# Order of four VectorE instructions per unit in the streams of a top-k sorting network

## The chip, the cores and the metric

The kernel runs on one core of one Trainium2 chip. The metric is the device time of one execution in microseconds (us); lower is better. Five engines work side by side: TensorE (PE), VectorE (DVE), ScalarE (ACT), GpSimd (POOL) and SyncE (SP, which issues DMAs). They meet only at semaphores.

## The reference

Two graph convolutions over 625 nodes of 768 features come first, then a mixture of 16 experts, of which each takes, for every token, the top half of its features:

```python
pe = softmax(posembed @ pos_w + pos_b, axis=-1)
y = mlp(hidden, sg_w, su_w, sd_w)
for i in range(16):
    gate_feature = hidden * pe[i] @ gate_w + gate_b
    gate_weight, gate_idx = top_k(gate_feature, 384)     # of 768, sorted
    gate_weight = softmax(gate_weight, axis=-1)
    gathered = take_along_axis(hidden, gate_idx, axis=-1)
    y = y + mlp(gathered * gate_weight, eg_w[i], eu_w[i], ed_w[i])
```

A layer norm and two dense layers close the program. So each of the 625 tokens needs, for each of the 16 experts, its 384 largest gate features in order (the keys) and the hidden values that belong to them (the payloads).

## The kernel before

The program runs `prepare`, two graph layers, `experts` and `output`. The change lies in `experts`, which takes most of the span. There 125 partitions hold 5 tokens each, and a sorting network of 55 stages (`STAGES`, line 85) orders all tokens at once. One turn of the loop is one expert (16 turns); the network of expert i runs beside the matrix products of expert i-1, which PE, ACT and POOL do between their parts of the network.

A stage is cut into units (`UNITS`, line 110; 93 per turn). In the 28 stages ahead of stage `APART` each stage has two units, which compare different halves of the keys and don't depend on each other within the stage: these are the streams, units 0 to 55. A unit u goes through these steps:

- ACT: `seed(i, u)` (line 1318, the copy is L1327) copies the first operands of the comparison into a bank of PSUM, the mask of u. There are `NMASK` = 3 banks, so u takes the bank of u-3 and waits (line 1326) until `pays_done` says that u-3 is done with it. It also waits for the maxima and minima of the units it reads.
- DVE: `larger_keys` (line 1396, L1402), the maximum of seed and second operand, written over the keys; it waits for `seeded` and for `mask_made` of the units up to u-2.
- DVE: `smaller_keys` (line 1404, L1411), the minimum; it reads what the maximum read, overwrites an operand of it, and waits for `maxed` of its own unit.
- PE: matmuls with a negated identity (L1112) subtract the larger keys from the seed in the mask bank, so that it is nonzero where a pair was swapped. They wait for `minned`.
- ACT: `copy_pays` (line 1329, L1341) and POOL: `add_pays` (line 1196, L1203) keep what the payload's first side was, each for a share of the columns; both wait for the payloads of the units up to u-2.
- DVE: `first_pays` (line 1413, L1436; L1423 in stage 0), a predicated copy: the first move of the payloads. It waits for the mask, for ACT's copy and for POOL's sum.
- DVE: `second_pays` (line 1438, L1453; L1444 in stage 0), the second move, from what was kept. It waits for `moved` of its first move and raises `pays_done`. POOL's `take_pays` (line 1205, L1210) makes the other share.

Each engine's program is written out in order by loops over u; nothing is scheduled by a planner. In the streams DVE goes, in iteration u, through unit u's keys and through the moves of older units: the second move of u-2 and the first move of u-1 (`sort`, lines 1463 to 1471). ACT's loop (line 1350) goes seed of u+1, copy of u, then the products' work that is due. From unit 56 on DVE goes maximum, minimum, first move of u-1, second move of u-1.

The iteration of the streams before:

```python
larger_keys(i, u)
if u > 1:
    second_pays(i, u - 2)
smaller_keys(i, u)
first_pays(i, u - 1)
```

Of the kernel before, what the change touches and what calls it, by code (L numbers as in the profile page):

```python
# [154 lines left out]
def part_of(view, part, parts):  # L155

    if parts == 1:
        return view
    dim = next(d for d in range(1, len(view.shape)) if view.shape[d] > 1)
    cut = (view.shape[dim] + 1) // 2  # L160
    return view[(slice(None),) * dim + (slice(0, cut) if part == 0 else slice(cut, view.shape[dim]),)]
# [175 lines left out]
def settle(engine, waits_over):  # L337

    engine.sem_inc(waits_over, 1)
# [445 lines left out]
def experts(nc, ffn, chunks, ident, neg_ident, ones, pe_t, h_tok, h_feat, y_tok, gate_w, gate_b, gate_loaded,  # L785
            m1_loaded):
    with ExitStack() as ctx:
# [90 lines left out]
        def compared(u):  # L878

            s = UNITS[u][0]  # L880
            return [part_in_banks(side, u) for side in pair((feat if s == 0 else key)[:, :], key_top[:, :], STAGES[s])]

        def results(u):

            s = UNITS[u][0]
            if s == JOIN:
                larger, smaller = joined(key_top[:, :])
                return part_in_banks(larger, u), fewer(smaller, u)
            larger, smaller = [part_in_banks(side, u) for side in pair(key[:, :], key_top[:, :], STAGES[s])]
            return larger, None if s == FLIP else smaller  # L890

        def payloads(u):

            s = UNITS[u][0]
            first, second = [part_in_banks(side, u) for side in pair(pay[:, :], pay_top, STAGES[s])]
            if s != JOIN:
                return first, second, first, second
            larger, smaller = joined(pay_top)
            return first, second, part_in_banks(larger, u), fewer(smaller, u)

        def pay_was(u):

            s, part, _ = UNITS[u]
            home = (u % 2) * (NT * KTOP // 2) if s < JOIN else part * (NT * KTOP // 4)
            return shaped_like(pay_side[:, home:NT * KTOP], payloads(u)[0])
# [4 lines left out]
        def seed_of(u):  # L910


            side, bank = compared(u)[0], mask_bank(u)
            dims = list(side.shape[1:])
            if columns(side) <= BANK or len(dims) == 1:
                return shaped_like(bank, side)
            if dims[0] % 2 == 0:
                rows = bank.rearrange("p (n q) -> p n q", n=dims[0])[:, :, 0:math.prod(dims[1:])]
                return rows if len(dims) == 2 else rows.rearrange("p n (m x) -> p n m x", x=dims[2])
            if len(dims) == 3 and dims[0] == 1 and dims[2] // GRP * 16 <= BANK:  # L920
                rows = bank.rearrange("p (n m q) -> p n m q", n=1, q=dims[2] // GRP * 16)
                return rows[:, :, 0:dims[1], 0:dims[2]]
            return shaped_like(bank, side)
# [16 lines left out]
        def mask_of(u):  # L940
            return seed_of(u).bitcast(I32)
# [452 lines left out]
        @block.vector  # L1394
        def _(dve):
            def larger_keys(i, u):
                s, part, _ = UNITS[u]
                dve.wait_ge(seeded, i * NU + (u + 1))
                if s > 0 and (part == 0 or s < APART):
                    dve.wait_ge(mask_made, i * NU + NEEDS[u])  # L1400
                    settle(dve, sort_waits)
                dve.tensor_tensor(results(u)[0], seed_of(u), compared(u)[1], ALU.max).then_inc(maxed, 1)  # L1402

            def smaller_keys(i, u):
                smaller, seed, second = results(u)[1], seed_of(u), compared(u)[1]
                if smaller is None:
                    return
                if UNITS[u][0] == JOIN:
                    seed, second = [side[:, 0:smaller.shape[1], :] for side in (seed, second)]
                dve.wait_ge(maxed, i * NU + (u + 1))  # L1410
                dve.tensor_tensor(smaller, seed, second, ALU.min).then_inc(minned, 1)  # L1411

            def first_pays(i, u):

                s, part, parts = UNITS[u]
                first, second, larger, _ = payloads(u)
                dve.wait_ge(mask_made, i * NU + (u + 1))
                settle(dve, sort_waits)
                if s == 0:
                    dve.wait_ge(pay_set, i * NSET + NSET)  # L1420
                    settle(dve, sort_waits)
                    row_b = part_of(pair(h_mixed, None, STAGES[0])[1], part, parts)
                    dve.copy_predicated(first, mask_of(u), row_b)  # L1423
                elif s == FLIP:
                    dve.wait_ge(pays_done, i * NU + FIRST[FLIP])
                    settle(dve, sort_waits)
                    dve.wait_ge(pays_taken, i * SUMS[NU] + SUMS[FIRST[FLIP]])
                    settle(dve, sort_waits)
                    dve.copy_predicated(larger, mask_of(u), second).then_inc(pays_done, 1)
                else:  # L1430
                    dve.wait_ge(pay_copied, i * MOVES[NU] + (MOVES[u] + 1))
                    settle(dve, sort_waits)
                    if SHARED[u]:
                        dve.wait_ge(pays_added, i * SUMS[NU] + (SUMS[u] + 1))
                        settle(dve, sort_waits)
                    dve.copy_predicated(larger, mask_of(u), second).then_inc(moved, 1)  # L1436

            def second_pays(i, u):
                s, part, parts = UNITS[u]
                first, second, _, smaller = payloads(u)  # L1440
                mask = mask_of(u)
                if s == 0:
                    row_a = part_of(pair(h_mixed, None, STAGES[0])[0], part, parts)
                    dve.copy_predicated(second, mask, row_a).then_inc(pays_done, 1)  # L1444
                elif s != FLIP:
                    was = pay_was(u)
                    if s == JOIN:
                        mask, was = mask[:, 0:smaller.shape[1], :], first[:, 0:smaller.shape[1], :]
                    elif SHARED[u]:
                        smaller, mask, was = [shares(side, u)[0] for side in (smaller, mask, was)]  # L1450
                    dve.wait_ge(moved, i * MOVES[NU] + (MOVES[u] + 1))
                    settle(dve, sort_waits)
                    dve.copy_predicated(smaller, mask, was).then_inc(pays_done, 1)  # L1453

            def top_key(i):
                dve.wait_ge(maxed, i * NU + NU)
                dve.tensor_scalar(neg_max[:, :], key_top[:, 0:NT], -1.0, None, ALU.mult).then_inc(max_ready, 1)

            def invert(e):
                dve.wait_ge(exp_ready, e * NT + NT)  # L1460
                dve.reciprocal(exp_sum[:, :], exp_sum[:, :]).then_inc(inv_ready, 1)

            def sort(i, last_one=False):
                for u in range(1, FIRST[APART]):
                    if u == WEIGH - 1 and not (isinstance(i, int) and i == 0):
                        invert(i - 1)
                    larger_keys(i, u)
                    if u > 1:
                        second_pays(i, u - 2)
                    smaller_keys(i, u)  # L1470
                    first_pays(i, u - 1)
                second_pays(i, FIRST[APART] - 2)
                for u in range(FIRST[APART], NU):
# [3 lines that stand above are left out]
                    if u == NU - 1:  # L1477
                        top_key(i)
                    second_pays(i, u - 1)
                if not last_one:  # L1480
                    larger_keys(i + 1, 0)
                    smaller_keys(i + 1, 0)
                first_pays(i, NU - 1)
                second_pays(i, NU - 1)

            larger_keys(0, 0)
            smaller_keys(0, 0)
            sort(0)
            with dve.Fori(1, NEXP - 1) as i:
                sort(i)  # L1490
            sort(NEXP - 1, last_one=True)
            invert(NEXP - 1)

# [119 lines left out]
```

## Time and profile before

| what | value |
|---|---|
| time of three runs | 7282.88, 7283.1, 7285.14 us; median 7283.1 us |
| profiled execution, its own time | 7276.05 us |
| its span, first to last instruction | 7274.2 us |
| mean granted TensorE clock | 0.929 of full speed |
| period of an ordinary turn, first key step to first key step | 358.4 us |
| streams of one turn (3073.8 to 3265.6 us) | 191.80 us |

The profile is one execution on the chip. A row in order of time gives the start in us from the span's start, the duration in us, the engine, the line, the operation and its operands, and in brackets the idle time ahead of it with what ended it. A row of a group gives the shape, the count, busy us and mean ns, and the idle time ahead with its releasers. A step is the difference of two starts. Starts lie closer than durations where one instruction begins before the one ahead has written its last result.

### The profile page before, as it was taken

What the parts mean: (1) busy time and instruction counts of PE and PEld (TensorE: products, weight loads), DVE (VectorE), ACT (ScalarE), POOL (GpSimd) and SP (SyncE); (2) the same over time, 40 slices, a digit from 0 to 9 for tenths busy, and PEclk for the clock granted to TensorE, in tenths of its full rate; (3) what the DMA queues carried; (4) which work ended last, traced back from release to release, by engine and by line L of the source; (5) the groups of instructions that cost most, each with busy time, mean ns of one, the idle gap of its engine ahead of it and who ended that gap; (6) DMA issues with size and microseconds to landing.
All of it is one profiled execution on the core that took longest, in us unless ns stands there. A gap on an engine that the chain in (4) does not pass through costs nothing. (4 is left out here: it accounts for less than half of the span.)

```text
span 7274.2 us, 76658 instructions
## 1 busy us (share of the span) xinstructions
PE 6098.4 (84%) x16985; PEld 3163.2 (43%) x16985; DVE 5469.2 (75%) x6633; ACT 2689.4 (37%) x4265; POOL 3557.8 (49%) x3592
## 2 busy tenths in 40 slices
PE   7989978888787878787878787878787878788888
PEld 5545544444343434343434343434343434344454
DVE  3011012989998989898989898989898989898760
ACT  0000000444444444444444444444444444444341
POOL 2333033546464646464646464646465555555540
PEclk9999999999999989898989898989898989898989
DMA  3365364000000000000000000000000000000101
GB/s 88 115 150 149 115 141 138 20 0 27 14 14 14 14 14 14 14 14 14 14 14 14 14 14 14 14 14 14 14 14 14 14 14 14 14 14 14 59 20 48
DMA packets 118220, 263.03 MB, mean 36 GB/s; under 512 B 39164, under 2 KB 49922, under 8 KB 117682
## 3 DMA queue, kind: packets, MB, share of 16 engines
q1 hardware_dynamic: 70322, 180.18, 7.0%
q0 software_dynamic: 47360, 77.17, 4.7%
q8 instruction: 156, 2.56, 0.2%
q14 instruction: 382, 3.13, 0.1%
HBM read 222.43 MB, written 34.58 MB: 35 GB/s over the span
## 5 line engine op out<-in xcount | busy, mean ns | idle before, releaser
L1112 PE MATMUL mask_ps<-key,neg_ident 125*125 125x480 f32 (+7 forms) x4128 | 1970.3, 599 | 648.2 <-DVE key L1411 644.8
L1210 POOL TENSOR_TENSOR pay<-pay_rest,pay 125x240 int32<-125x240 int32 (+6 forms) x1104 | 1044.8, 946 | 1360.1 <-DVE pay L1436 1355.5
L1327 ACT COPY mask_ps<-key 125x960 f32<-125x960 f32 (+7 forms) x1136 | 952.3, 838 | 1555.5 <-DVE pay L1453 1229.1
L1112 PEld LDWEIGHTS mask_ps<-key,neg_ident 125*125 125x125 f32 x4128 | 759.5, 198 | 1624.3 <-DVE key L1411 1120.2
L1436 DVE COPY_PREDICATED pay<-mask_ps,pay 125x480 f32<-125x480 int32 (+5 forms) x1104 | 1230.3, 1114 | 182.6 <-PE mask_ps L1112 114.0
L1203 POOL TENSOR_TENSOR pay_rest<-pay 125x240 int32<-125x240 int32 (+6 forms) x1104 | 1041.5, 943 | 438.8 <-DVE pay L1453 283.1
L1402 DVE TENSOR_TENSOR key<-mask_ps,key 125x480 f32<-125x480 f32 (+5 forms) x1104 | 1085.8, 983 | 53.0 <-PE mask_ps L1112 44.6
L1411 DVE TENSOR_TENSOR key<-mask_ps,key 125x480 f32<-125x480 f32 (+5 forms) x1104 | 1088.2, 986 | 8.3
L1112 PE MATMUL mask_ps<-key_top,neg_ident 125*125 125x480 f32 (+3 forms) x1472 | 625.5, 553 | 321.9 <-DVE key_top L1411 280.6
L1341 ACT COPY pay_rest<-pay 125x480 f32<-125x480 f32 (+6 forms) x1104 | 612.4, 555 | 466.3 <-POOL pay L1210 281.2
L1453 DVE COPY_PREDICATED pay<-mask_ps,pay_rest 125x480 f32<-125x480 int32 (+6 forms) x1104 | 739.3, 670 | 39.7
L1059 PE MATMUL slot_ps<-gate_w,xs 128*125 128x384 f32 x1920 | 746.2, 529 | 0.0
L1070 PE MATMUL slot_ps<-w_exp,hid 128*125 128x384 f32 x1920 | 718.2, 515 | 9.1 <-issue 9.1
L1046 PE MATMUL slot_ps<-u_feat,w_exp 128*128 128x312 f32 (+1 forms) x2304 | 677.3, 433 | 0.4 <-ACT u_feat L1263 0.4
L622 PE MATMUL ps_msg<-w_rel,h_feat 128*125 128x384 f32 x1920 | 619.7, 486 | 2.3 <-ACT h_feat L554 2.3
L1210 POOL TENSOR_TENSOR pay_rest<-pay_rest 125x480 int32<-125x480 int32 (+3 forms) x288 | 288.4, 1001 | 613.3 <-DVE pay_rest L1436 610.6
L723 POOL DMA_INDIRECT rows_a<-messages_dram,idx_now_a x200 | 242.9, 1214 | 647.4 <-DVE idx_now_a L760 599.8
L1046 PEld LDWEIGHTS slot_ps<-u_feat,w_exp 128*128 128x128 f32 x2304 | 447.2, 194 | 257.7 <-issue 122.8
L1112 PEld LDWEIGHTS mask_ps<-key_top,neg_ident 125*125 125x125 f32 x1472 | 271.2, 206 | 643.0 <-DVE key_top L1411 448.8
L1059 PEld LDWEIGHTS slot_ps<-gate_w,xs 128*125 128x125 f32 x1920 | 377.0, 203 | 351.5 <-issue 194.5
L1070 PEld LDWEIGHTS slot_ps<-w_exp,hid 128*125 128x125 f32 x1920 | 380.9, 199 | 317.0 <-issue 143.4
L633 DVE COPY y_out<-ps_msg 125x768 f32<-125x768 f32 x40 | 38.3, 958 | 612.0 <-PE ps_msg L622 612.0
(179 smaller groups left out, 5901.9 us busy)
## 6 DMA issues: line engine op xcount, KB each, us to landing
w_rel<-L_gnn_W SPq DMA_DIRECT2D x16, 2304.0 KB, 23.4
w_exp<-L_ffn_ed_w SPq DMA_DIRECT2D x16, 2304.0 KB, 8.4
messages_dram<-y_out SPq DMA_DIRECT2D x16, 1875.0 KB
w_exp<-L_ffn_eg_w SPq DMA_DIRECT2D x16, 1152.0 KB, 5.3
w_exp<-L_ffn_eu_w SPq DMA_DIRECT2D x16, 1152.0 KB, 8.4
root_w<-L_gnn_root SPq DMA_DIRECT2D x2, 2304.0 KB
w_exp<-L_ffn_sg_w SPq DMA_DIRECT2D x4, 1152.0 KB, 5.9
w_exp<-L_ffn_su_w SPq DMA_DIRECT2D x4, 1152.0 KB, 8.6
```

The source lines that it names most:

```text
L622: last = pe.matmul(slots[n % 2][0:TP, half, 0:HALF], h_feat[:, k, t * TP:(t + 1) * TP], w_rel[j][:, k, cols], start=(k == 0), stop=(k == K ...
L1046: last = pe.matmul(slots[bank][:, 0:count], weight(bank, k), ins[:, k, first:first + count], start=(k == 0), stop=(k == nk - 1))
L1059: last = pe.matmul(slot, xs[:, t % 2, k, :], gate_w[:, k, cols], start=False, stop=(k == KD - 1))
L1070: last = pe.matmul(slots[bank][0:TP, 0:HALF], hid[:, f, t * TP:(t + 1) * TP], down_w[:, f, half * HALF:(half + 1) * HALF], start=(f == 0), ...
L1112: last = pe.matmul(mask, neg_ident[0:TP, 0:TP], operand, start=False, stop=True, skip_group_check=True)
L1203: pool.tensor_tensor(shares(pay_was(u), u)[1].bitcast(I32), first, second, ALU.add).then_inc(pays_added, 1)
L1210: pool.tensor_tensor(second, shares(pay_was(u), u)[1].bitcast(I32), first, ALU.subtract).then_inc(pays_taken, 1)
L1327: act.copy(seed_of(u), compared(u)[0]).then_inc(seeded, 1)
L1402: dve.tensor_tensor(results(u)[0], seed_of(u), compared(u)[1], ALU.max).then_inc(maxed, 1)
L1411: dve.tensor_tensor(smaller, seed, second, ALU.min).then_inc(minned, 1)
L1436: dve.copy_predicated(larger, mask_of(u), second).then_inc(moved, 1)
L1453: dve.copy_predicated(smaller, mask, was).then_inc(pays_done, 1)
```

## The change

In the streams the minimum directly follows its maximum; the second move of unit u-2 and the first move of unit u-1 come behind it. Nothing else is touched: every instruction, every wait and every operand stays.

```diff
                     larger_keys(i, u)
+                    smaller_keys(i, u)
                     if u > 1:
                         second_pays(i, u - 2)
-                    smaller_keys(i, u)
                     first_pays(i, u - 1)
```

On DVE, this is the passage from a stage of 720 columns (125x16x3x15) to one of 960 (125x8x120) in the streams. L1402 is a maximum, L1411 its minimum, L1436 a first move, L1453 a second move:

```order
 L1402 TENSOR_TENSOR key<-mask_ps,key 125x16x3x15
+L1411 TENSOR_TENSOR key<-mask_ps,key 125x16x3x15
 L1453 COPY_PREDICATED pay<-mask_ps,pay_rest 125x8x30
-L1411 TENSOR_TENSOR key<-mask_ps,key 125x16x3x15
 L1436 COPY_PREDICATED pay<-mask_ps,pay 125x16x3x15
 L1402 TENSOR_TENSOR key<-mask_ps,key 125x8x120
+L1411 TENSOR_TENSOR key<-mask_ps,key 125x8x120
 L1453 COPY_PREDICATED pay<-mask_ps,pay_rest 125x8x3x15
-L1411 TENSOR_TENSOR key<-mask_ps,key 125x8x120
 L1436 COPY_PREDICATED pay<-mask_ps,pay 125x16x3x15
```

Each L1411 has moved up over one L1453; between a second move and the next maximum now stands one instruction, a first move, instead of two.

On ACT, at the same passage, the order is the same before and after. L1327 is a seed and L1341 a payload copy, and the semaphores that each waits for stand in brackets:

```order
L1327 COPY mask_ps<-key 125x16x45 [waits pays_done,minned,maxed]
L1341 COPY pay_rest<-pay 125x240 [waits pays_taken,pays_done]
L1327 COPY mask_ps<-key 125x16x45 [waits pays_done,minned,maxed]
L1341 COPY pay_rest<-pay 125x360 [waits pays_taken,pays_done]
L1327 COPY mask_ps<-key 125x8x120 [waits pays_done,minned,maxed]
L1341 COPY pay_rest<-pay 125x360 [waits pays_taken,pays_done]
```

Nothing moved here; what moved is the second move on DVE that raises `pays_done`, for which each of these seeds waits.

## Rows read from the trace of the kernel before

**Rows 1.** The page, busy us, share of the span and instructions of each engine.

```profile
PE 6098.4 (84%) x16985; PEld 3163.2 (43%) x16985; DVE 5469.2 (75%) x6633; ACT 2689.4 (37%) x4265; POOL 3557.8 (49%) x3592
```

**Rows 2.** Stretches: length, busy us of PE, PEld, DVE, ACT, POOL; clock; DMA.

```profile
6651.00:6874.00 223.00, 200.09 (x615) 117.09 (x616) 183.92 (x221) 94.23 (x168) 129.24 (x132) 0.93 0.11 38
3230.00:3240.00 10.00, 10.00 (x23) 5.00 (x23) 6.38 (x9) 3.51 (x5) 3.04 (x4) 0.73 0.01 2
3073.80:3265.60 191.80, 162.25 (x440) 81.89 (x441) 181.71 (x221) 89.04 (x151) 125.12 (x130) 0.93 0.04 13
```

**Rows 3.** DVE in order of time, one unit of the streams.

```profile
3171.58 1.13 DVE L1402 TENSOR_TENSOR key<-mask_ps,key 125x960 f32<-125x960 f32 x1
3172.64 0.75 DVE L1453 COPY_PREDICATED pay<-mask_ps,pay_rest 125x450 f32<-125x450 int32 x1
3173.27 1.13 DVE L1411 TENSOR_TENSOR key<-mask_ps,key 125x960 f32<-125x960 f32 x1
3174.32 1.37 DVE L1436 COPY_PREDICATED pay<-mask_ps,pay 125x900 f32<-125x900 int32 x1
3175.58 1.13 DVE L1402 TENSOR_TENSOR key<-mask_ps,key 125x960 f32<-125x960 f32 x1
```

**Rows 4.** ACT in order of time, the seed behind that second move.

```profile
3173.47 0.96 ACT L1327 COPY mask_ps<-key 125x960 f32<-125x960 f32 x1 [2.18 <-DVE pay L1453]
```

**Rows 5.** DVE in order of time, behind the streams: maximum and minimum of 960.

```profile
3050.73 1.16 DVE L1402 TENSOR_TENSOR key_top<-mask_ps,key_top 125x960 f32<-125x960 f32 x1
3051.92 1.16 DVE L1411 TENSOR_TENSOR key_top<-mask_ps,key_top 125x960 f32<-125x960 f32 x1
```

**Rows 6.** DVE in order of time, maxima of 480 and the instruction behind.

```profile
3063.61 0.64 DVE L1402 TENSOR_TENSOR key_top<-mask_ps,key_top 125x480 f32<-125x480 f32 x1
3064.28 0.66 DVE L1411 TENSOR_TENSOR key_top<-mask_ps,key_top 125x480 f32<-125x480 f32 x1
...
3125.07 0.64 DVE L1402 TENSOR_TENSOR key<-mask_ps,key 125x480 f32<-125x480 f32 x1
3125.63 0.68 DVE L1453 COPY_PREDICATED pay<-mask_ps,pay_rest 125x480 f32<-125x480 int32 x1
```

**Rows 7.** ACT and DVE, a seed and the maximum that waits for it.

```profile
3105.81 0.80 ACT L1327 COPY mask_ps<-key 125x720 f32<-125x720 f32 x1
...
3106.78 0.91 DVE L1402 TENSOR_TENSOR key<-mask_ps,key 125x720 f32<-125x720 f32 x1 [0.20 <-ACT mask_ps L1327]
```

**Rows 8.** DVE by line and shape, streams of one turn: first moves.

```profile
L1436 DVE COPY_PREDICATED pay<-mask_ps,pay 125x960 f32<-125x960 int32 x12 | 14.9, 1245 | 4.6 <-PE mask_ps L1112 2.4 <-ACT pay_rest L1341 1.0 <-POOL pay_rest L1203 0.7
...
L1436 DVE COPY_PREDICATED pay<-mask_ps,pay 125x720 f32<-125x720 int32 x10 | 10.2, 1017 | 3.6 <-PE mask_ps L1112 3.6
L1436 DVE COPY_PREDICATED pay<-mask_ps,pay 125x840 f32<-125x840 int32 x8 | 9.3, 1167 | 0.0
...
L1436 DVE COPY_PREDICATED pay<-mask_ps,pay 125x480 f32<-125x480 int32 x12 | 8.8, 730 | 1.2 <-POOL pay_rest L1203 1.2
...
L1436 DVE COPY_PREDICATED pay<-mask_ps,pay 125x900 f32<-125x900 int32 x6 | 7.5, 1250 | 0.0
...
L1436 DVE COPY_PREDICATED pay<-mask_ps,pay 125x930 f32<-125x930 int32 x4 | 5.4, 1344 | 0.2 <-issue 0.2
```

**Rows 9.** ACT by line and shape, the same stretch: seeds.

```profile
L1327 ACT COPY mask_ps<-key 125x960 f32<-125x960 f32 x13 | 12.5, 962 | 27.3 <-DVE pay L1453 19.8 <-DVE pay L1444 5.3 <-DVE key L1411 2.2
L1327 ACT COPY mask_ps<-key 125x720 f32<-125x720 f32 x10 | 7.7, 770 | 8.1 <-DVE pay L1453 8.1
L1327 ACT COPY mask_ps<-key 125x840 f32<-125x840 f32 x8 | 6.9, 868 | 10.8 <-DVE pay L1453 10.8
L1327 ACT COPY mask_ps<-key 125x480 f32<-125x480 f32 x12 | 6.8, 570 | 19.9 <-DVE pay L1453 16.7 <-DVE pay L1444 3.2
L1327 ACT COPY mask_ps<-key 125x900 f32<-125x900 f32 x6 | 5.5, 920 | 9.3 <-DVE pay L1453 9.3
```

**Rows 10.** DVE in order of time, the longest wait of the streams of that turn.

```profile
3237.79 0.96 DVE L1436 COPY_PREDICATED pay<-mask_ps,pay 125x720 f32<-125x720 int32 x1 [3.10 <-PE mask_ps L1112]
```

## Prediction

> **What bounds the kernel now.** I read the page first, then one turn of the expert loop by stretches, then VectorE (DVE) and ScalarE (ACT) in order of time. The page [rows 1] puts PE at 84% of the span and DVE at 75%, which decides nothing, since only the expert stage is touched. The streams of one turn (3073.8 to 3265.6) tell more [rows 2]: of 191.80 us DVE is busy 181.71, PE 162.25, POOL 125.12, ACT 89.04. DVE sets the pace there. The rows by shape [rows 8] hold nearly all of its idle time, 9.6 us a turn in front of the first moves (L1436): 4.6 us at the 960-column ones (PE 2.4, ACT 1.0, POOL 0.7), 3.6 at the 720 ones (PE), 1.2 at the 480 ones (POOL), 0.2 at the 930 ones. Then one unit in order of time [rows 3]: maximum, old second move, minimum, first move, next maximum, each starting about 0.1 us before the one ahead has ended.
>
> The last turn is another case [rows 2]: 223.00 us, DVE busy only 183.92, PE 200.09. There PE is nearer to being the bound.
>
> About 0.2% (15 us) is what a measurement of this kernel can tell from no change.
>
> **The change, part by part.** Nothing is added or removed. In each turn the units 2 to 55 (54 of them) get the minimum ahead of the second move of unit u-2; 54 x 16 = 864 places. PE, ACT, POOL and SP keep their order, and no DMA moves.
>
> *First term: the minimum now waits for the instruction just ahead of it.* The minimum waits on `maxed`, and so far the second move covered that. Ahead of a second move the 960-column maximum lasts from 3171.58 to the next start at 3172.64, a step of 1.06 [rows 3]. Where a minimum follows its maximum directly, in the later stages, the step is 3051.92 - 3050.73 = 1.19 [rows 5]. The same for 480 columns: 0.56 with a move behind, 0.67 with the minimum [rows 6]. So 0.13 and 0.11, taken as 0.12. The other two seams stay as they are: a minimum in front of a move, and a second move in front of an instruction that waits for nothing recent. 54 x 0.12 = 6.5 us a turn, all of it on DVE, which is the bound.
>
> The Trainium skill (VectorE: DVE Perf Modes, "The DRAIN you can't avoid") says that a chain of DVE instructions pays the emptying of the pipe whether or not a semaphore stands between them, "the semaphore costs nothing extra here". By that this term would be zero. The steps just named contradict it, so the sum keeps 0.12.
>
> *Second term: the seed comes later, and the next maximum waits for it.* This is the larger one. The mask has three banks. ACT's seed of unit u+1 (L1327) refills the bank of unit u-2, so it waits on `pays_done`, which the second move of u-2 raises. Before, two instructions lay between that move and the maximum of u+1: the minimum (about 1 us) and the first move of u-1. Now only the first move does. From the rows: a second move ends at 3172.64 + 0.75 = 3173.39 [rows 3] and the seed starts at 3173.47 [rows 4]: 0.08, taken as 0.09 for the rounding. A seed ends at 3105.81 + 0.80 = 3106.61 and the maximum that waits for it starts at 3106.78 [rows 7], 0.17 later. So seed plus 0.26 us must fit into the first move less its two overlaps with its neighbours, 0.12 and 0.11 [rows 3], taken as 0.22 together. The wait is 0.26 + seed - (first move - 0.22), if positive. Moves and seeds are read from their shapes [rows 8, 9]; which seed falls to which move follows from the shapes of the stages:
> - 480-column moves (0.73): ten seeds of 720 (0.77) wait 0.52 each, two of 960 (0.96) 0.71: 6.6 us.
> - 720-column moves (1.02): eight seeds of 840 (0.87) wait 0.33, two of 960 wait 0.42: 3.5.
> - 840-column moves (1.17): six seeds of 900 (0.92) wait 0.23, two of 960 wait 0.27: 1.9.
> - 900-column moves (1.25) six times 0.19 and 930-column moves (1.34) four times 0.10, with seeds of about 0.96: 1.5.
> - the twelve 960-column moves (1.25) have seeds of 480 (0.57): 0.83 fits into 1.03, no wait.
>
> Together 13.5 us a turn. Behind the waiting maximum stand its minimum, the next second move and so the next seed, in one ring: the waits add up and none is made good in a later unit. Who waits for that: PE for the minimum, POOL's add of the next unit for the second move. ACT's payload copy and POOL's add for unit u start from the same second move and are needed by the first move of u, one iteration on. They lose the minimum (about 1 us) and keep a first move, a maximum, a minimum and a second move, over 2 us; and ACT is busy for 46% of the stretch, POOL for 65% [rows 2]. So I cost them at nothing. If that cover went, it would show as first moves that wait for ACT or POOL, at 1.0 and 1.9 us a turn now [rows 8].
>
> *Third term: what comes back.* The minimum, and with it PE's masks, comes earlier by a second move less 0.12, and DVE itself comes later to each first move. So the 9.6 us of waits shrink. Bounds: nothing comes back, or all of it. I take some 1.3 us from each of PE's two groups of waits (2.4 and 3.6): the second move's step of 0.63 [rows 3] less 0.12, and two seed waits of about 0.4; from POOL's 1.9 some 1.4; from the rest 0.5. That is 4.5 a turn, near the middle. What is late next is then the seed.
>
> *Sum.* An ordinary turn: 6.5 + 13.5 - 4.5 = 15.5 us; fifteen of them 233. In the last turn, where DVE idles 223.00 - 183.92 = 39 us and PE is the fuller engine, I let half of the 20 us disappear: 10. Together 243 us on the profiled execution's 7276.05 us, or 7519. The median of the runs shown, 7283.1, lies 7.0 above that execution, so I forecast 7283.1 + 243 = **7526 us**, slower by 3.3%.
>
> **The rivals.**
> - *Faster.* PE's masks are what the streams wait for, and they come earlier. Price: all waits vanish, 15 x 9.6 plus some 20 in the last turn, 164 us, against 16 x 6.5 = 104 for the first term: 60 us faster, 7223. It needs every seed to stay hidden; it decides from the point where what comes back in a turn exceeds what the pairs and seeds cost (9.6 at most against 20.0). For it speaks that PE is the most frequent releaser [rows 8]. Against it: the seed's 1.03 us behind a 480-column move that leaves 0.51. 3%. Where the two sides meet within 15 us it is no change, 2%.
> - *The seeds are hidden after all*, if the handoffs are shorter than in the rows: 15 x (6.5 - 4.5) + 3 = 33, 7316. 3%.
> - *The pair costs nothing.* The minimum starts behind its maximum as soon as any instruction would: the sum loses 15 x 6.5 + 3 = 101 and gives 7425. Against it stand the two dependent steps [rows 5, 6]. 3%. This is what the skill's sentence above would give.
> - *PE's clock falls more often.* PE idles more in each unit. In 3230 to 3240 the granted clock was 0.73, so part of it passed at the 1.2 GHz level instead of 2.4 [rows 2], and a first move in it waited 3.10 us for PE [rows 10]. Three such waits more a turn: 16 x 9.3 = 149 more, 7675. Against it: masks get more time before they are needed. 10%. The Trainium skill (TensorE: Matmul & The Clock Gate, Part 1) says that the lower level is the default and activity releases it, which points the same way; this trace shows the low stretch, not the rule.
> - That the change does not do what it says is excluded: the order of DVE's instructions shows each minimum moved.
>
> **How the numbers follow.** The forecast's mechanism, pairs and seeds, has 79%. Its own range goes by the third term: all 9.6 back gives 15 x 10.4 = 156 and nothing for the last turn, 7439; nothing back gives 15 x 20.0 + 20 = 320, 7603. For 8 in 10 I reach a little lower, to the pair that costs nothing, and up into the clock's case: 7425 to 7630. Slower by over 0.2%: 79 + 10 + 3 + 3 = 95%; within 2%; faster 3%.
>
> **What would show it.** In the changed profile: maximum to minimum steps of 1.19 and 0.67 in the streams; maxima of the 720- and 840-column units waiting on ACT's seed (L1327) for 0.3 to 0.5 us each, some 13 us a turn; first moves' waits on PE and POOL cut to about half; streams of about 207 us instead of 191.8; the stages behind the streams unchanged. I am wrong if the maxima show no idle time on ACT, if streams stay under 197 us, or if PE's waits grow instead of shrinking.

## The result, and the profile after

The changed kernel takes 7537.63 us (median of 4 runs, 7535.84 to 7577.58) against 7284.12 for the kernel before: ratio 1.0359, 95% interval 1.0324 to 1.0394. (The ratio is one of means; the medians lie 253.5 us apart, a ratio of 1.0348.) The forecast was 7526. The profiled execution took 7537.53 us, 261.5 more than that of before.

The page's row of busy times, which answers to [rows 1], has the instruction counts of before, and the span is longer. DVE stays at 75%, although its busy time is 146 us up: time in which two instructions overlap counts once, and fewer of them overlap now.

```profile
PE 6204.3 (82%) x16985; PEld 3185.4 (42%) x16985; DVE 5615.4 (75%) x6633; ACT 2678.1 (36%) x4265; POOL 3539.6 (47%) x3592
```

The stretches of the changed kernel that answer to [rows 2]: streams and later stages of two turns one behind the other (length, busy us of PE, PEld, DVE, ACT, POOL, then the granted clock):

```profile
3163.90:3375.10 211.20, 172.75 (x442) 85.86 (x443) 191.05 (x222) 88.53 (x151) 123.09 (x129) 0.89 0.03 12
3375.10:3538.90 163.80, 129.71 (x328) 61.34 (x328) 145.10 (x150) 72.25 (x105) 72.87 (x75) 0.93 0.04 16
3538.90:3750.20 211.30, 172.40 (x442) 85.52 (x442) 190.92 (x221) 88.36 (x152) 122.99 (x129) 0.88 0.03 12
3750.20:3911.40 161.20, 125.35 (x329) 59.00 (x328) 145.13 (x150) 72.18 (x105) 73.04 (x75) 0.96 0.04 16
```

And the later stages of the turn of before, which the prediction took as untouched:

```profile
3265.60:3432.30 166.70, 133.14 (x330) 63.34 (x328) 145.23 (x151) 72.37 (x105) 72.09 (x74) 0.91 0.04 15
```

So the streams went from 191.8 to 211.2 us. The later stages, whose instructions are the same, became shorter, from 166.7 to 163.8 or 161.2 in turn, while their clock rose from 0.91 to 0.93 or 0.96.

DVE and then ACT of the changed kernel in order of time, at the passage from 480 to 720 columns:

```profile
3247.88 0.66 DVE L1411 TENSOR_TENSOR key<-mask_ps,key 125x480 f32<-125x480 f32 x1
3248.45 0.69 DVE L1453 COPY_PREDICATED pay<-mask_ps,pay_rest 125x480 f32<-125x480 int32 x1
3249.04 0.68 DVE L1436 COPY_PREDICATED pay<-mask_ps,pay 125x480 f32<-125x480 int32 x1
3250.17 0.91 DVE L1402 TENSOR_TENSOR key<-mask_ps,key 125x720 f32<-125x720 f32 x1 [0.45 <-ACT mask_ps L1327]
3251.11 0.91 DVE L1411 TENSOR_TENSOR key<-mask_ps,key 125x720 f32<-125x720 f32 x1
3251.93 0.42 DVE L1453 COPY_PREDICATED pay<-mask_ps,pay_rest 125x240 f32<-125x240 int32 x1
```

```profile
3249.23 0.76 ACT L1327 COPY mask_ps<-key 125x720 f32<-125x720 f32 x1 [1.76 <-DVE pay L1453]
```

Both prices stand in these rows. The second move ends at 3249.14; the seed starts 0.09 later and ends at 3249.99; the maximum starts 0.18 behind that. The first move was over at 3249.72, so DVE stood still for 0.45 us, and without the seed it would have gone on 0.11 before the end: 0.56 lost against 0.52 forecast for this pair of shapes. Then the minimum starts 0.94 behind its maximum, although the maximum lasts 0.91; the second move, which doesn't wait for the minimum, starts 0.82 behind it, although that lasts 0.91 too: 0.12 for the dependent pair.

By shape, in the streams of that turn, first moves and a maximum (answering to [rows 8]):

```profile
L1436 DVE COPY_PREDICATED pay<-mask_ps,pay 125x960 f32<-125x960 int32 x12 | 14.9, 1245 | 3.8 <-PE mask_ps L1112 1.5 <-ACT pay_rest L1341 1.3 <-POOL pay_rest L1203 1.0
...
L1436 DVE COPY_PREDICATED pay<-mask_ps,pay 125x720 f32<-125x720 int32 x10 | 10.1, 1010 | 3.7 <-PE mask_ps L1112 3.3 <-issue 0.4
...
L1402 DVE TENSOR_TENSOR key<-mask_ps,key 125x720 f32<-125x720 f32 x10 | 9.1, 908 | 4.0 <-ACT mask_ps L1327 4.0
L1436 DVE COPY_PREDICATED pay<-mask_ps,pay 125x480 f32<-125x480 int32 x12 | 8.7, 724 | 0.7 <-POOL pay_rest L1203 0.7
```

The maxima of 720 columns now wait 4.0 us a turn for their seeds, and the first moves wait no less than before: 9.6 us a turn in all against 9.4 (mean of turns 3 to 14, counted from 0).

To see every seam, I took all DVE rows of the streams of turns 3 to 14 and summed, for each kind, start minus end of the row ahead (negative where it starts early). Means per turn, in us (the differences are taken before rounding):

| in front of | before | after | difference |
|---|---|---|---|
| maxima | -5.7 | 6.5 | +12.1 |
| minima | -6.0 | 1.9 | +7.9 |
| first moves | 5.6 | 4.3 | -1.2 |
| second moves | -4.4 | -4.4 | 0.0 |
| duration of maxima and minima | 105.7 | 107.0 | +1.3 |
| streams | 191.5 | 211.4 | +19.8 |
| later stages | 166.3 | 162.6 | -3.7 |

### The profile page after: what moved, and what is told of

Its sections match the earlier page's. It is cut to its first block and busy times, and to the rows that moved or that the text cites. A ratio compares the mean times of both kernels' runs of the same rounds, so it can differ in the third digit from the quotient of the medians.

```text
span 7535.7 us, 76658 instructions
## 1 busy us (share of the span) xinstructions
PE 6204.3 (82%) x16985; PEld 3185.4 (42%) x16985; DVE 5615.4 (75%) x6633; ACT 2678.1 (36%) x4265; POOL 3539.6 (47%) x3592
## 5 line engine op out<-in xcount | busy, mean ns | idle before, releaser
L1112 PE MATMUL mask_ps<-key,neg_ident 125*125 125x480 f32 (+7 forms) x4128 | 2049.8, 619 | 789.9 <-DVE key L1411 786.0
L1327 ACT COPY mask_ps<-key 125x960 f32<-125x960 f32 (+7 forms) x1136 | 952.0, 838 | 1978.0 <-DVE pay L1453 1664.3
L1112 PEld LDWEIGHTS mask_ps<-key,neg_ident 125*125 125x125 f32 x4128 | 782.7, 206 | 1828.4 <-DVE key L1411 1316.5
L1436 DVE COPY_PREDICATED pay<-mask_ps,pay 125x480 f32<-125x480 int32 (+5 forms) x1104 | 1228.5, 1113 | 169.9 <-PE mask_ps L1112 96.8
L1402 DVE TENSOR_TENSOR key<-mask_ps,key 125x480 f32<-125x480 f32 (+5 forms) x1104 | 1093.8, 991 | 177.4 <-ACT mask_ps L1327 125.1
L1411 DVE TENSOR_TENSOR key<-mask_ps,key 125x480 f32<-125x480 f32 (+5 forms) x1104 | 1101.8, 998 | 38.1
L1341 ACT COPY pay_rest<-pay 125x480 f32<-125x480 f32 (+6 forms) x1104 | 611.8, 554 | 445.9 <-POOL pay L1210 261.4
L1453 DVE COPY_PREDICATED pay<-mask_ps,pay_rest 125x480 f32<-125x480 int32 (+6 forms) x1104 | 738.4, 669 | 39.7
L1070 PE MATMUL slot_ps<-w_exp,hid 128*125 128x384 f32 x1920 | 695.2, 501 | 8.6 <-issue 8.6
```

The lines of the kernel that those rows point to most:

```text
L1070: last = pe.matmul(slots[bank][0:TP, 0:HALF], hid[:, f, t * TP:(t + 1) * TP], down_w[:, f, half * HALF:(half + 1) * HALF], start=(f == 0), ...
L1112: last = pe.matmul(mask, neg_ident[0:TP, 0:TP], operand, start=False, stop=True, skip_group_check=True)
L1327: act.copy(seed_of(u), compared(u)[0]).then_inc(seeded, 1)
```

## The experiments

Two prices are to be told apart, the dependent pair (0.12 us a place) and the late seed (13.5 us a turn), from three rivals: one price for every moved minimum; late payload copies on ACT and POOL; PE, by its masks or its clock. The edits E1 to E4 and E7 concern DVE's order alone and are shown against the kernel before. The experiments ran beside runs of the kernel before that took 7271 to 7274 us; ratios are to those.

**E1: the new order only where the first move has 960 columns.**

```diff
+                    early = columns(payloads(u - 1)[0]) == 960
+                    if early:
+                        smaller_keys(i, u)
                     if u > 1:
                         second_pays(i, u - 2)
-                    smaller_keys(i, u)
+                    if not early:
+                        smaller_keys(i, u)
```

> The new order only in the 13 units a turn whose first move (unit u-1) has 960 columns; the other 41 keep the old order. Two prices (0.12 us for a dependent pair, and a seed wait only where the first move is too short to cover the seed): 13 x 16 x 0.12 = 25 us slower and no idle time of maxima on the seed there, so 7284 to 7310 against 7284. One price for every moved minimum (254 us over 864 places, 0.29 each): 61 us, 7345. PE's clock as the cause: streams at 0.93 as before, nothing lost, 7284.

Measured: 7253.92 against 7272.83, ratio 0.9968 (0.9958 to 0.9979): faster by 0.3%. Streams and later stages of one of its turns:

```profile
3076.10:3269.90 193.80, 165.19 (x440) 83.46 (x441) 183.13 (x222) 88.63 (x151) 124.67 (x130) 0.91 0.04 13
3269.90:3431.00 161.10, 125.56 (x330) 59.04 (x328) 144.90 (x150) 72.17 (x105) 71.76 (x74) 0.96 0.04 16
```

In the streams the expectation holds: the seams ahead of the minima cost 2.0 us more a turn (13 x 0.15), those ahead of the maxima nothing, and the streams are 2.3 us longer. The total went the other way because the later stages took 161.1 us in every turn from the third on, at a clock of 0.96. E1 is the fastest of the versions that leave nothing out, and it is faster in the later stages only.

**E2: the new order in the other 41 units** (the same edit with `< 960`).

> The new order only in the other 41 units a turn, with first moves below 960 columns. Two prices: 41 x 0.12 + 13.5 = 18.4 us a turn in the streams, some 4 back in the later stages, so 16 x 14.4 = 230 us, 7515 (7490 to 7550), with the same maxima waiting on the seed as in the changed kernel. One price for every place: 41 x 16 x 0.29 = 190 us, 7474. PE's clock as the cause: a lower clock in the streams (0.89) and first moves that wait for PE.

Measured: 7463.7, ratio 1.0257 (1.0239 to 1.0275), 191 us by the medians. In the table's terms: ahead of the maxima +12.4 us a turn, the whole of the changed kernel's seed wait with 13 fewer moved minima; ahead of the minima +5.9; first moves -3.4; streams +15.8, later stages -4.7. One price for every place is out: E1 and E2 cost 2.3 and 15.8 us in the streams, 0.18 and 0.39 a place. It came out below my figure mostly because here the first moves' waits did shrink, although the mean clock of its streams was as low as 0.90.

**E3: the second move behind the first.**

```diff
                     larger_keys(i, u)
+                    smaller_keys(i, u)
+                    first_pays(i, u - 1)
                     if u > 1:
                         second_pays(i, u - 2)
-                    smaller_keys(i, u)
-                    first_pays(i, u - 1)
```

> Maximum, minimum, first move of u-1, second move of u-2: nothing is left between the second move and the next maximum that waits for its seed, so the suspected cost is made larger in every unit. Seed theory: each unit waits for 0.26 + seed, and loses the overlap of 0.11: the 53 seeds sum to 43.3 us, with 0.37 each 62.9 us a turn, plus 6.5 for the pairs, less up to 9 of first-move waits: 60 to 69 us a turn, 8250 to 8390 us. If only the dependent pair costs, the order is worth the same as the changed kernel: 7537. If late payload copies on ACT and POOL are the cost: first moves wait for them, and the maxima do not wait for the seed.

Measured: 8366.44, ratio 1.1502 (1.1482 to 1.1522), in the range of the seed theory. Whom DVE waited for in the streams of one turn (us, times, longest):

```profile
DVE key L1402 <- ACT mask_ps L1327: 55.2, 50, 2.6
DVE pay L1436 <- PE mask_ps L1112: 8.9, 4, 3.6
DVE key L1402 <- PE mask_ps L1112: 5.4, 5, 1.2
DVE pay L1436 <- ACT pay_rest L1341: 1.9, 1, 1.9
DVE pay L1436 <- POOL pay_rest L1203: 0.6, 1, 0.6
```

Nearly all of it is the maxima on the seed: in the table's terms +63.6 us a turn ahead of the maxima, where the formula gave 62.9 (4.3 of it are put to PE). The second move is later still here, and yet the first moves wait 2.5 us in all for the payload copies and sums of ACT and POOL: that rival is out as the cause.

**E4: the minimum last.**

```diff
                     if u > 1:
                         second_pays(i, u - 2)
-                    smaller_keys(i, u)
                     first_pays(i, u - 1)
+                    smaller_keys(i, u)
```

> Maximum, second move of u-2, first move of u-1, minimum: no dependent pair, the seed as well covered as before the change, but the minimum and PE's masks about 1 us later. It prices the masks' lateness by itself. If the masks have slack, as the forecast holds (only two groups of PE waits a turn), the loss is small: those waits grow by about 1 us each and some short units begin to wait, 2 to 10 us a turn, 7315 to 7440. If the streams hang on PE's masks, every unit waits: over 0.5 us x 54 a turn, 7700 or more.

Measured: 8180.34, ratio 1.1242 (1.1223 to 1.1261). My figure for it was far too low. One turn's streams:

```profile
DVE pay L1436 <- PE mask_ps L1112: 42.0, 42, 3.2
DVE pay L1436 <- POOL pay_rest L1203: 7.9, 7, 1.4
DVE pay L1436 <- ACT pay_rest L1341: 5.1, 4, 1.3
```

Between a minimum and the first move that uses its mask only a maximum and a second move were left, two instructions fewer than before, and 42 first moves waited 1.0 us each. So PE's masks need between two and four instructions of time: late minima are dear. That they are early in the change was still worth little, since before it most masks were already in time.

**E5 and E6: seeds of a quarter of their columns, in the new and in the old order.**

```diff
-                act.copy(seed_of(u), compared(u)[0]).then_inc(seeded, 1)
+                to, side = seed_of(u), compared(u)[0]
+                if s < APART:
+                    to, side = [part_of(part_of(view, 0, 2), 0, 2) for view in (to, side)]
+                act.copy(to, side).then_inc(seeded, 1)
```

> The changed kernel with seeds that copy only about a quarter of their columns in the streams (part of the keys is left out, the rest of the work stands). Seed theory: a seed of 180 to 240 columns takes about 0.35 us, so 0.26 + 0.35 = 0.61 fits into all but the 480-column first moves (0.51): about 1 us a turn is left of the 13.5, and the pairs' 6.5 stay; against the same cut in the old order 16 x 6.5 = 104 us at most, less what comes back in the later stages: 7340 to 7400. If the pair alone is the cost, or PE's masks: still about 250 us over the old order with the same cut.

> The control: the old order with the same quarter seeds. In the old order the seeds are hidden but for 0.2 us a turn, so all theories expect 7284 within 0.5%; anything faster is what ACT's shorter work is worth by itself.

Measured: 7368.28 (ratio 1.0127, 1.011 to 1.0144) and 7210.28 (0.9914, 0.9898 to 0.9931). Streams of one turn, new order and then old:

```profile
3100.90:3300.30 199.40, 168.51 (x440) 84.28 (x441) 187.78 (x222) 62.57 (x151) 124.28 (x130) 0.89 0.03 13
```

```profile
3057.10:3245.20 188.10, 160.35 (x440) 81.27 (x441) 181.17 (x222) 63.66 (x150) 125.33 (x130) 0.93 0.04 13
```

With short seeds the new order's streams fall from 211.4 to 199.2 us (mean of turns 3 to 14), and the seams ahead of the maxima fall by 11.0 of the 12.1. Between the two orders 10.1 us a turn remain: 7.9 ahead of the minima, 1.6 ahead of the maxima, 0.8 in longer minima, -0.3 ahead of first moves. The 158 us between these two kernels are above the 104 I allowed for the pair, by seeds that are still not quite hidden, the longer minima, and first moves whose waits did not shrink, at a clock of 0.89 against 0.93 in these two turns. The control itself was 0.9% faster than the kernel before: its streams took 189.1 us and its later stages 163.3, where the clock was 0.93 instead of 0.91. Which part of that is ACT's shorter work and which the clock is not shown.

**E7: the same seams behind the streams, in the old order.**

```diff
                     larger_keys(i, u)
+                    parted = UNITS[u][1:] == (0, 2) and UNITS[u][0] != FLIP
+                    if parted:
+                        first_pays(i, u - 1)
                     smaller_keys(i, u)
-                    first_pays(i, u - 1)
+                    if not parted:
+                        first_pays(i, u - 1)
```

> The old order in the streams. Behind the streams, in the first unit of each two-unit stage (10 a turn), the first move of the older unit is put between the maximum and its minimum, so neither the minimum nor the second move follows what it waits for. By the pair's price (0.12) and that of a second move behind its first (1.38 against 1.12, so 0.26): 10 x 16 x 0.38 = 61 us faster, 7223, if PE and ACT do not wait for the later minimum; 7284 or more if they do, since that minimum is about 1.1 us later.

Measured: 7280.18, ratio 1.0009 (0.9999 to 1.0019). No gain. DVE is busy 143.7 us in its later stages against 145.2, but over the whole run its maxima wait 94.4 us instead of 44.6 for PE's masks of the keys (and 90.3 instead of 113.9 for those of the joined keys), and its first moves behind the streams wait 2.6 us a turn longer for masks and POOL's sums. So the saving went into waits, as the expectation had it for that case. The later stages took 167.1 us a turn against 166.3, at a clock of 0.93 against 0.91.

**E8 and E9: more PE work in the streams, in the new and in the old order.**

```diff
                     room(n)
+                    for _ in range(2):
+                        pe.matmul(slots[bank][:, 0:count], weight(bank, 0), ins[:, 0, first:first + count],
+                                  start=True, stop=True)
```

> The changed kernel with two more matmuls ahead of each of the 24 gate and up products of a turn (their results are overwritten): about 48 x 0.27 = 13 us more PE work, all within the streams. If the low clock there (0.89) comes from PE's idle time and is what kept the first moves waiting on PE: the streams' clock rises to 0.93 or more, those waits fall from 4.9 us a turn to 3 or less, the streams stay at 209 to 211 us, and the ratio to the kernel before stays at 1.036 or below. If PE is simply late by its work: streams 3 to 10 us longer a turn, ratio 1.042 to 1.058. The seed waits and the pairs stay in both.

> The control: the same 13 us of PE work in the old order, whose streams run at 0.93. If the clock decides: 0.95 or more and no longer than 191.8 us, ratio 0.99 to 1.005. If the work decides: PE, busy 162 of 191.8 us, is late more often, streams 3 to 10 us longer, ratio 1.006 to 1.022.

Measured: 7625.13 (ratio 1.0486, 1.0469 to 1.0504) and 7459.21 (1.0261, 1.0238 to 1.0285). Most of E8's total is not in the ordinary turns: the edit also fell on the products of the last turn, whose streams took 268.1 us instead of 232.0 (E9: 261.5 instead of 223.0), and on those behind it, so the totals do not part the two sides. In the ordinary turns the extra work cost the new order 1.0 us (212.33 against 211.36) and the old one 7.1 (198.65 against 191.52). The streams of two turns of E8 and of one of E9:

```profile
2059.76:2274.75 214.99, 192.79 (x538) 105.01 (x539) 191.54 (x221) 88.71 (x151) 123.32 (x129) 0.89 0.03 12
2435.86:2646.31 210.45, 185.86 (x538) 101.76 (x539) 191.42 (x221) 88.50 (x151) 123.01 (x129) 0.92 0.04 12
```

```profile
3124.20:3323.10 198.90, 182.15 (x536) 100.49 (x537) 182.75 (x222) 89.76 (x151) 125.21 (x130) 0.94 0.04 13
```

Neither expectation came out whole. The new order's clock rose (0.88 to 0.91 in the mean of turns 3 to 14, by turns 0.89 to 0.93) and the work was nearly free, as the clock's side had it; the first moves' waits for PE stayed, which it did not. Between the two turns of E8, whose instructions are the same, the clock differs, and with it these waits: 9.3 us at 0.89 and 6.3 at 0.92. What is shown: the same work costs the new order 6 us a turn less than the old. How much of that is slack that the change gave PE, and how much the risen clock, these two runs don't part.

## Why the prediction was right

*The pair (6.5 us a turn).* Right. Ahead of the minima +7.9, less the 1.5 that the first moves gain since they now stand behind a second move (which lets the next start 0.11 early, not 0.08): 6.4. I had said that this seam would not change. Beside it the minima last 0.015 us longer directly behind their maxima (0.8 a turn), which the sum didn't have.

*The seed (13.5).* Right in mechanism, place and nearly in size: 12.1 ahead of the maxima, 4.0 us of idle time at the 720-column ones alone. E3 made the cost large by the formula, E5 took it away, and E2 shows that it lies in the 41 units named.

*What comes back (-4.5, in the streams).* This step failed, in place and cause. "So the 9.6 us of waits shrink": in the ordinary turns they didn't. Without the seam's 1.5 the first moves stand 0.3 us worse than before. Instead the later stages, which I took as unchanged, gave 3.7 back, nearly all of it in their maxima's waits for PE's masks (8.7 us a turn before, 5.2 after). The two errors nearly cancel, and that is luck: the turn cost 16.1 us, forecast 15.5. Of the signs named, waits cut to about half and streams of about 207 us did not come (211.4). Rows show what happened. The clock of the streams fell from 0.93 to 0.88, as the rival on the clock had it, and PE was late again, in part at other places; the clock of the later stages rose. The last wait of the streams is an example, DVE and then PE of the changed kernel:

```profile
3366.76 0.72 DVE L1453 COPY_PREDICATED pay<-mask_ps,pay_rest 125x480 f32<-125x480 int32 x1
3368.82 1.27 DVE L1436 COPY_PREDICATED pay<-mask_ps,pay 125x930 f32<-125x930 int32 x1 [1.34 <-POOL pay_rest L1203]
```

```profile
3365.17 1.58 PE L1059 MATMUL slot_ps<-gate_w,xs 128*125 128x384 f32 x3
3366.59 1.73 PE L1112 MATMUL mask_ps<-key,neg_ident 125*125 125x480 f32 x4
```

The bracket names POOL, but POOL's sum for this unit (450 columns) was done at 3364.35. What came late was the mask: PE began it at 3366.59, behind gate products, though its minimum had ended at 3362.70. Most of these products passed at the lower level of the clock (row as in [rows 2]):

```profile
3360.00:3366.00 6.00, 6.00 (x10) 2.38 (x9) 5.73 (x7) 2.25 (x4) 3.37 (x4) 0.50 0.00 0
3366.00:3372.00 6.00, 5.84 (x17) 2.74 (x15) 4.63 (x5) 2.33 (x3) 2.23 (x2) 0.99 0.00 0
```

Judged like this, by when the copies and sums themselves ended, the first moves' idle time is 7.9 us a turn of late masks (8.1 before), 1.0 of ACT's copies (none before) and 0.7 of POOL's sums (1.2). ACT's share is one first move a turn, which before waited as long for its mask in most turns. So the payload copies that I costed at nothing did cost nothing; the prediction's 1.0 for ACT and 0.7 of its 1.9 for POOL, read from brackets, were masks too.

That the clock sets such waits shows in turns of one kernel with the same instructions. The wait of [rows 10] is 3.1 to 3.2 us in eleven of the kernel before's turns 2 to 14, and 0.40 in the other two. Here is one of these two (POOL's sum was done here too; the mask came last), then the 8 us ahead of it and, for comparison, ahead of the wait of [rows 10]:

```profile
4309.25 0.96 DVE L1436 COPY_PREDICATED pay<-mask_ps,pay 125x720 f32<-125x720 int32 x1 [0.40 <-POOL pay_rest L1203]
```

```profile
4301.24:4309.24 8.00, 6.42 (x20) 3.32 (x20) 7.62 (x11) 3.88 (x6) 4.33 (x6) 1.00 0.01 4
3229.80:3237.79 7.99, 7.99 (x18) 3.96 (x17) 4.38 (x6) 2.77 (x4) 2.34 (x3) 0.64 0.01 2
```

And in the first turn (turn 0), whose products differ from those of the others but not between the two kernels, the streams have a clock of 0.95 before and after. There the third term holds: the first moves' idle time falls from 7.1 to 0.8 us, and the streams grow by 14.8 us, not 19.8. The kernel before, then the changed one:

```profile
1282.25:1471.75 189.50, 170.58 (x508) 97.28 (x509) 181.69 (x221) 83.83 (x141) 121.02 (x123) 0.95 0.06 19
```

```profile
1286.38:1490.69 204.31, 177.59 (x511) 95.34 (x511) 191.13 (x221) 81.79 (x140) 117.78 (x122) 0.95 0.05 18
```

So the change does give masks time, and in the ordinary turns a lower clock takes it back, at the long waits at least. The mean clock does not tell the waits by itself (E2), since it matters which masks a low stretch delays. Why the clock falls lower in the changed kernel's streams is not shown, and no run held it up in an ordinary turn.

*The last turn (+10).* Streams 232.0 against 223.0, later stages (to the last maximum) 172.8 against 174.6: 7.2 us.

*The rivals.* Faster, hidden seeds and a free pair are refuted by the rows above. The free pair was the sentence of the Trainium skill (VectorE: DVE Perf Modes, "The DRAIN you can't avoid"); this trace disagrees with that sentence, by the steps of 0.94 and 0.82 in the rows of DVE above. The clock's rival is right that the clock falls in the streams, but its price of 9.3 us a turn is not seen: the first moves' waits grew by 0.3 us instead of shrinking by 4.5, and the later stages gave 3.7 back.

## What to carry to other kernels

Before an instruction is moved, ask for whom the instructions that it passes were a cover: here the second move covered the minimum's wait for its maximum, and the minimum covered ACT's refill of a buffer that the second move releases. In a ring of engines with few buffers, the price of a shorter cover can be read from the trace: release to start, duration, end to start, less what is left between. Gains and losses of PE's clock can be part of the result of a reordering, and can show in stages that weren't touched. And where an instruction waits for several others, the name in the bracket has to be checked against the end of each.

## What the runs showed that I had not expected

The same later stages, instruction for instruction, take 161.1 us at a granted clock of 0.96, 163.8 at 0.93 and 166.6 at 0.91, and a kernel keeps to a pattern in the one profiled execution of each: eleven of the kernel before's turns 1 to 14 have a period near 358.4 us, the changed kernel's mostly alternate between 372.5 and 375.0, and E1's are near 355.0 from the third turn on. Where the low stretches fall in a turn moves the total by up to 5 us a turn, about 1% of this kernel; E1, whose streams are 2.3 us longer, is faster than the kernel before by that alone.
